# All eight chunks of x loaded ahead into one tile, in the first projection of an attention kernel

**Trace summary.** How to read it: one execution, slowest core, us unless ns; L and a number is a source line. 1 busy time by engine, 2 the same in 40 slices (tenths; PEclk the granted TensorE clock), 3 DMA queues, 4 the chain that set the end, 5 groups by cost and what they waited for, 6 DMA issues and landing times. The chain is left out here.

```text
span 661.3 us, 11912 instructions; the slowest of 8 cores (646.1 to 661.3 us)
## 1 busy us (share of the span) xinstructions
PE 558.4 (84%) x4346; PEld 338.6 (51%) x4346; DVE 426.4 (64%) x1607; ACT 300.4 (45%) x542; POOL 161.6 (24%) x245
## 2 busy tenths in 40 slices
PE   3739967899999999999999997789981469998697
PEld 2427723344555555554555554566641246766475
DVE  4535597799978879788667741553621769882652
ACT  1413402455666666666776665232340023445341
POOL 2314510011101221312211676223332000000233
PEclk9778967899999999999999999789985569999899
DMA  5489997987062000000000000000469744000001
GB/s 155 81 168 145 79 98 127 165 186 181 8 186 75 2 1 2 3 1 1 2 1 3 2 4 1 1 0 0 51 86 148 156 126 96 2 3 4 1 17 63
DMA packets 38091, 40.23 MB, mean 61 GB/s; under 512 B 12798, under 2 KB 31726, under 8 KB 37906
## 3 DMA queue, kind: packets, MB, share of 16 engines
q1 hardware_dynamic: 36882, 39.31, 33.7%
q0 software_dynamic: 1152, 0.17, 0.2%
HBM read 26.91 MB, written 9.12 MB: 54 GB/s over the span
## 5 line engine op out<-in xcount | busy, mean ns | idle before, releaser
L938 ACT ACTIVATE full_probs<-full_pS 116x696 f32<-116x696 f32 (+4 forms) x320 | 186.1, 628 | 123.2 <-PE full_pS L866 103.4
L952 DVE TENSOR_REDUCE full_maxes<-full_pM 116x1 f32<-116x444 f32 (+7 forms) x261 | 145.6, 592 | 27.5 <-PE full_pM L828 25.6
L828 PE MATMUL full_pM<-full_k_local,full_q_local 117*116 117x401 bf16 (+10 forms) x352 | 118.2, 348 | 2.3 <-DVE full_maxes L961 1.4
L882 PE MATMUL full_pO<-full_probs,v_far 116*32 116x348 f32 (+4 forms) x1280 | 108.4, 411 | 0.2
L866 PE MATMUL full_pS<-full_q_local,full_k_local 120*116 120x348 bf16 (+4 forms) x512 | 104.3, 282 | 3.0 <-ACT full_probs L938 2.5
L961 DVE CUSTOM_DVE_ANT_0 masked<-full_pM,mask_wide 116x380 bf16<-116x380 f32 (+9 forms) x160 | 83.3, 528 | 28.6 <-issue 27.0
L828 PEld LDWEIGHTS full_pM<-full_k_local,full_q_local 117*116 117x116 bf16 x352 | 43.7, 129 | 66.5 <-DVE full_maxes L952 36.1
L866 PEld LDWEIGHTS full_pS<-full_q_local,full_k_local 120*116 120x116 bf16 (+1 forms) x512 | 63.3, 131 | 22.6 <-ACT full_probs L938 12.1
L1348 DVE CUSTOM_DVE_ANT_0 band_masked<-band_pM,mask_q 128x256 bf16<-128x256 f32 (+1 forms) x138 | 48.8, 404 | 16.2 <-issue 15.3
L1337 ACT ACTIVATE band_probs<-band_pS 128x1024 f32<-128x1024 f32 (+2 forms) x40 | 37.6, 942 | 42.7 <-PE band_pS L1273 42.3
L1232 PE MATMUL band_pM<-band_k_op,band_q_op 96*128 96x256 bf16 (+1 forms) x138 | 28.1, 300 | 19.2 <-DMA band_k_op<-k_parts 18.5
(11 more groups left out here) (200 smaller groups left out, 862.8 us busy)
## 6 DMA issues: line engine op xcount, KB each, us to landing
band_q_op<-q_parts SPq DMA_DIRECT2D x18, 145.0 KB, 3.5
band_k_op<-k_parts SPq DMA_DIRECT2D x18, 145.0 KB, 3.6
full_k_local<-k_parts SPq DMA_DIRECT2D x12, 200.5 KB
full_k_local<-k_parts SPq DMA_DIRECT2D x6, 401.0 KB
full_q_local<-q_parts SPq DMA_DIRECT2D x24, 72.5 KB
full_q_local<-q_parts SPq DMA_DIRECT2D x12, 145.0 KB
q_parts<-proj_b_parts SPq DMA_DIRECT2D x4, 348.0 KB, 8.3
k_parts<-proj_b_parts SPq DMA_DIRECT2D x4, 348.0 KB, 10.2
```

What stands on the lines that cost most here:

```text
L828: pe.matmul(bank[0:QW, 0:p.width], queries(s, h, p.tile * QW, QW, rows), keys(h, p.key, p.width, rows), start=True, stop=True).then_inc(ri ...
L882: mm = pe.matmul(pO[VW * h:VW * (h + 1), unit.lo:unit.width], v_sb[0:rows, unit.tile, g * HG + h], probs[0:rows, u % 2, h, unit.lo:unit.wi ...
L938: act.activation(probs[0:rows, u % 2, 2 * pair:2 * pair + 2, unit.lo:unit.width], pS[0:rows, pair, :, unit.lo:unit.width], ACT.Exp).then_i ...
L952: dve.reduce_max(out, bank[0:QW, 0:p.width], AX.X).then_inc(ring_read, 1)
```

**Timings so far.**

| what | value |
|---|---|
| timed runs | 656.55 and 698.17 us, median 677.36 |
| profiled execution | 663.1 us |
| span of its slowest core (3) | 661.3 us (all cores: 646.1 to 661.3) |
| TensorE busy | 558.4 us, 84% |
| VectorE busy | 426.4 us, 64% |
| ScalarE busy | 300.4 us, 45% |
| GpSimd busy | 161.6 us, 24% |
| granted TensorE clock, mean of a core | 0.915 to 0.927 |

**Reference program.**

```python
def _layernorm(x, axis=-1, eps=1e-05):
    m = jnp.mean(x, axis=axis, keepdims=True)
    v = jnp.var(x, axis=axis, keepdims=True)
    return (x - m) / jnp.sqrt(v + eps)

def _L0_attn_a_ref(x, Wq, Wk, Wv, Wo):      # x is (4, 2048, 256), 16 heads of 16
    q = (x @ Wq.T).reshape(Bv, Tv, H, D).transpose(0, 2, 1, 3)
    k = (x @ Wk.T).reshape(Bv, Tv, H, D).transpose(0, 2, 1, 3)
    v = (x @ Wv.T).reshape(Bv, Tv, H, D).transpose(0, 2, 1, 3)
    scores = jnp.einsum('bhqd,bhkd->bhqk', q, k) / scale
    ...
    attn = jax.nn.softmax(scores + bias[None], axis=-1)
    out = jnp.einsum('bhqk,bhkd->bhqd', attn, v)
    return out @ Wo.T

x = x + _L0_attn_a_ref(_layernorm(x, axis=-1), ...)
x = x + _L0_ffn_ref(_layernorm(x, axis=-1), ...)
x = x + _L0_attn_b_ref(_layernorm(x, axis=-1), ...)
x = x + _L0_ffn_ref(_layernorm(x, axis=-1), ...)
```

**Patch.** The tile of x holds all 23 tiles (23 KB a partition in place of 12). Every chunk has a semaphore of its own. SyncE issues the load of chunk 0, the three weights, and then the loads of chunks 1 to 7, before its first wait; in the loop over chunks only stores are left. The statistics wait for the chunk's own semaphore. The order of work on the other engines is as before.

```diff
--- before.py
+++ after.py
@@ -154,13 +154,12 @@
         return memory.enter_context(nc.psum_tensor(f"{stage}_{name}", shape, F32))
 
     NJ = 4
-    X_BUFFERS = 3
     if loaded:
         *w_sb, qk_bias, v_bias = weights
     else:
         w_sb = [sb(f"w{n}_sb", [P, CH, C]) for n in "qkv"]
         v_bias = sb("v_bias", [P, C])
-    xt = sb("xt", [P, X_BUFFERS, NJ, C]) if x_tiles is None else None
+    xt = sb("xt", [P, X_TILES, C]) if x_tiles is None else None
     stats = sb("stats", [P, 2, NJ, 6])
     meanvar = sb("meanvar", [P, 2, NJ, 2])
     vareps = sb("vareps", [P, 2, NJ])
@@ -180,7 +179,7 @@
     pV = psum("pV", [P, 2, 2, C])
 
     if x_tiles is None:
-        x_loaded = [sem(f"x_loaded{i}") for i in range(X_BUFFERS)]
+        x_loaded = [sem(f"x_loaded{c}") for c in range(len(chunks))]
     if not loaded:
         w_loaded = sem("w_loaded")
     const_set = sem("const_set")
@@ -205,7 +204,8 @@
 
         ch = chunks[c]
         if x_tiles is None:
-            return xt[0:ch.width, c % X_BUFFERS, 0:ch.tiles]
+            first = x_column(chunks, c)
+            return xt[0:ch.width, first:first + ch.tiles]
         return x_tiles[0:ch.width, ch.start // QW:ch.start // QW + ch.tiles]
 
     def goes_direct(it):
@@ -234,8 +234,7 @@
 
         def load_x(c):
             first, tiles = x_column(chunks, c), chunks[c].tiles
-            sp.dma_start(xt[:, c % X_BUFFERS, 0:tiles], x_rows[:, first:first + tiles]
-                         ).then_inc(x_loaded[c % X_BUFFERS], 16)
+            sp.dma_start(xt[:, first:first + tiles], x_rows[:, first:first + tiles]).then_inc(x_loaded[c], 16)
 
         if x_tiles is None:
             load_x(0)
@@ -243,13 +242,9 @@
             for w, src in zip((w_sb[1], w_sb[0], w_sb[2]), (weights[1], weights[0], weights[2])):
                 sp.dma_start(w[:], src.rearrange("(h p) d -> p h d", p=P)).then_inc(w_loaded, 16)
         if x_tiles is None:
-            for c in range(1, X_BUFFERS):
+            for c in range(1, len(chunks)):
                 load_x(c)
         for c, ch in enumerate(chunks):
-            if x_tiles is None and c + X_BUFFERS < len(chunks):
-
-                sp.wait_ge(xn_done, c + 1)
-                load_x(c + X_BUFFERS)
             for i, it in enumerate(of_chunk[c], -len(of_chunk[c])):
 
                 sp.wait_ge(low_done, it.n + 1)
@@ -301,7 +296,7 @@
     def statistics(dve, c):
         ch = chunks[c]
         if x_tiles is None:
-            dve.wait_ge(x_loaded[c % X_BUFFERS], 16 * (c // X_BUFFERS + 1))
+            dve.wait_ge(x_loaded[c], 16)
         else:
             wait_rows(dve, c)
         for j in range(ch.tiles):
```

**Effect.** Change in run time: -1.3%.

With the change the kernel took 651.12 us (median of 11 runs) against 661.15 us before (median of 10). The ratio is 0.987, 95% interval 0.984 to 0.991: 8.4 us, and 6 to 11 us by the interval. The forecast was 10.5 us off, 647.5 us. (Executions in which one die was disturbed stand in the medians but not in the ratio.)

A forecast was written before the change was run, and what follows sets the result against it. TensorE's hole at chunk 4 near the program's head was taken as what the change acts on: 10.0 plus 2.2 us, less 1.7, gives 10.5 us off about 658 us, so 647.5 us, range 638 to 662.

The forecast's parts named there:

- The first term: First projection: with chunk 4's load there in time, TensorE goes on where it stopped, saving 10.0 us.
- The second term: First projection, after the hole: 16 products of v took 5.84 us against 3.62 before it, so 2.2 us more saved.
- The sum of 12.2 us: At the first projection's end: the closed hole and the avoided slow restart together save 12.2 us.
- chunk 4 would be there by about 25 us: First projection: last 14 tiles (1.8 MB) take 11 us at 160 GB/s after the first 16 us; VectorE wants chunk 4 at 31.9.
- The level taken for the kernel before: Whole kernel before the change: about 658 us, between the 656.55 us run and the 663.1 us profiled one.
- The discount of 1.7 us: Behind the projection: 1.7 us taken off for losses, as stores and the row of maxima meet a full DMA.
- the local keys' loads might move up by less than TensorE: Behind the projection: these loads begin only at 103 us, when all stores have landed; no separate size given.
- The strongest way to the other side: Early loads delay chunks 1, 2 and stores; DMA backlog sets local attention's start; 12 us become waiting, time stays 659 us.

**Why the prediction was right, and where a term was mis-sized.**

The main cause of the gain is the closed hole at chunk 4, the fifth chunk of x. Before the change its load was issued at 28.60 us, behind 12 stores and five constant tables in SyncE's order; VectorE idled 11.50 us for it and TensorE 10.00. With the change the load is issued in the first 8 us and TensorE goes on without a gap. With this one load put back and all others early, the kernel took 669.0 us beside 668.26 for the kernel before: the whole gain was gone. (On that chip many cores of both ran at a lower clock, told in the last section; the cores at the usual clock span 650.6 us beside 651.6.) With three buffers as before and only the order changed, so that each load is issued one chunk sooner, the first attention matmul came at 69.1 us, as with the change (68.9), against 80.9 before (one profile each, not taken side by side). It took 651.78 us beside 668.26 on the same chip; by the cores at the usual clock alone, it spans 6.8 us less.

The buffer was not what the load waited for. It was free once chunk 1 was normalised; the kernel before, core 3, VectorE and then the DMA queue of SyncE:

```profile
12.87 0.73 DVE L322 TENSOR_SCALAR proj_a_xn<-proj_a_xt,proj_a_meanvar,proj_a_rstd 116x256 f32<-116x256 f32 x2 [1.09 <-POOL proj_a_rstd L275]
...
18.57 7.57 SPq L259 DMA_DIRECT2D q_extra<-proj_a_parts  x12
...
28.09 0.47 SPq L733 DMA_DIRECT2D q_extra<-const_q_fixed  x1
```

Chunk 1 was done at 13.60 us, 15 us before the load was issued. The steps of the prediction, one by one:

- The first term, 10.0 us for the hole in TensorE, held: chunk 4's transposes start at 37.49 us instead of 47.86 (slowest cores), right behind the products before them.
- The second term, 2.2 us for the slow restart, held: the 16 products of v behind the transposes take 3.62 us instead of 5.84. The granted clock from 32 to 48 us is 1.00, where it was 0.75 with the hole in it.
- The sum of 12.2 us at the projection's end came out at 12.0 us (mean of eight cores), 13.2 us between the slowest cores.
- That chunk 4 would be there by about 25 us held with room: on the slowest core no x load took over 10.5 us to land and the last was issued at 7.3 us, so all of x was there by 18 us. The working was pessimistic twice. It put 14 tiles behind what the first 16 us had moved, though four of them (chunk 3) had been issued by 10.5 us before the change too, and it took 160 GB/s, where the first 16 us now move 230.
- The level taken for the kernel before, 658 us, was about 1 us low: its seven runs between 656.55 and 662.29 us average 659.2.
- The discount of 1.7 us for what is lost behind the projection was the mis-sized term: 4.0 us were given back, in one place. The first scores of the attention wait for the first row of maxima (a row of their query operand, which GpSimd sends once the leading scores have been reduced), which lands as the last stores do (on the slowest core the scores start at 93.40 us, and SyncE's wait for its last store ends at 93.87). The backlog of stores ended only 7.5 us sooner, the projection 12.0, so the wait grew from 3.0 to 7.0 us. With the stores of chunks 5 to 7 held until that row had landed, the wait was 0. TensorE's wait for the second row, 3.1 us before and 2.9 after (means), did not grow. The prediction had named the row and the full DMA, but gave no working for their size; the wait of TensorE for that transfer stood in the trace before, 4.02 us on the slowest core, and was the row to start from. (That this length is also the 4.0 us by which the wait grew is chance; the growth is about the 12.0 us of the projection less the 7.5 of the backlog.) With 4.0 in place of 1.7 the forecast would have been 8.2 us, and 8.4 were measured. The time alone does not judge between them: its interval of 6 to 11 us holds the forecast 10.5 as well, and when the change was run again beside the kernel before, on another occasion, it gained 12 us (7 to 17). It is the trace that shows the term, and there in one execution of each kernel.
- That the local keys' loads might move up by less than TensorE held (7.5 against 12.0 us), and in the change no matmul waits for them. The strongest way to the other side, by which the early loads hold back chunks 1 and 2 and the DMA backlog turns the whole head start into a later wait, was half right in its mechanism: nothing was held back at the projection's end (12.0 us gained), and the DMA backlog does take part of the head start, but a third of it, not all. How near it is was shown by holding stores back: with the local loads issued at 116.6 us, 23 us later than with the change, TensorE waited 14.22 us for them (slowest core) and the time rose, to 657.5 us beside 651.78 for the kernel with three buffers on the same chip.
- The room for all of x in SBUF is not what pays for the most part, since the order alone closes the hole with three buffers. Putting back the loads of chunks 5 to 7 alone cost 2.4 us (657.55 against 655.11 on one chip, four runs each, whose ranges just overlap).

On the wait for the row of maxima, the Trainium skill, page "DMA: Bandwidth & Descriptors", section "Queues, rings and completion order", says that a DMA engine goes round-robin between its queues, one packet at a time. By that rule the row, three transfers of 4.5 KB in GpSimd's queue, would not stand behind the whole backlog of SyncE's. The traces differ: on all eight cores, before and after, the scores that wait for it start 0.3 to 1.7 us ahead of the local loads, which wait for the last store, and with that backlog held back there was no wait at all. Nor is it the stores as such: with chunk 4's load alone put back, four cores issued the row after SyncE had gone on to the local loads, and it landed about 8 us later (on core 0 issued by 98.69 us, scores at 107.05). The measurement decides; why the row lands so late was not found.

**What to carry to other kernels.**

A load that arrives late needn't lack a buffer: look at when it was issued and what stands ahead of it in the program of the engine that issues it, and try moving the issue before adding buffers, as that costs no memory. When a hole near the head of a kernel is closed, the gain ends at the next thing that did not move, here a DMA backlog; before the forecast, find the first wait for a transfer behind the hole, take its present length, and ask how much sooner that backlog ends: the wait grows by the difference to the head start. Transfers that look free to postpone may feed a load that has little slack.

**What the runs showed of the hardware that had not been expected.**

On one chip the kernel before took 668 us, not the 661 of the result, and the kernel with chunk 4's load put back 669. On most of their cores the mean granted clock was 0.87 to 0.90 instead of 0.91 to 0.93. Stretches of the kernel with chunk 4's load put back, core 7 and then core 4 of one execution (the clock is the third number from the right):

```profile
140.00:150.00 10.00, 9.93 (x64) 5.04 (x61) 9.29 (x29) 5.01 (x8) 3.09 (x8) 0.81 0.73 178
160.00:170.00 10.00, 10.00 (x67) 4.75 (x65) 9.52 (x27) 5.38 (x9) 3.10 (x8) 0.81 0.02 6
180.00:200.00 20.00, 19.84 (x145) 10.51 (x145) 15.11 (x50) 11.26 (x21) 3.51 (x9) 0.81 0.13 36
220.00:240.00 20.00, 20.00 (x160) 10.44 (x159) 16.93 (x52) 13.54 (x20) 4.91 (x11) 1.00 0.01 2
```

```profile
140.00:150.00 10.00, 9.80 (x69) 4.45 (x67) 9.65 (x34) 5.71 (x9) 0.00 (x0) 1.00 0.87 183
160.00:170.00 10.00, 9.73 (x66) 4.45 (x67) 9.84 (x29) 5.27 (x9) 0.00 (x0) 1.00 0.06 18
180.00:200.00 20.00, 19.53 (x183) 10.54 (x181) 15.50 (x49) 13.31 (x27) 0.42 (x1) 1.00 0.61 167
```

In these stretches core 7 holds a steady 0.81, between the two levels of 1.2 and 2.4 GHz (0.50 and 1.00), until past 200 us, while TensorE is as busy as on core 4 at 1.00. It had 0.81 already from 64 to 81 us, in the stage behind the hole, where core 4 had 1.00. It comes in pairs of cores: in this execution 0, 1, 6 and 7 had it, and in all 23 runs of these two kernels on that chip (92 pairs) both cores of a pair had it or neither. Such a core spans 662 to 663 us (means), one without it 651. Two kernels without the hole (three buffers with every load one chunk sooner, and the change with the stores of chunks 5 to 7 held), run on the same chip in the same stretch of time, never showed it (64 core spans). On another chip the change never did, and the kernel before hardly (3 of 40 core spans under 0.908, in its five runs under 673 us). So on one chip it goes with the hole; what sets it off stays open. The change itself was not run on that chip.

The Trainium skill, page "TensorE: Matmul & The Clock Gate", Part 1, knows a third state beside the two, 13/16 of the clock (81.2%, 1.95 GHz), set by a peak-current limit; the 0.81 agrees with it. It says that the limit takes the whole die; here pairs of cores had it, one pair of each die in the profiled execution (0 and 1, 6 and 7).
